# Three of six groups of identity products in the first stage left out

**Profile.** One profiled execution on the slowest core, in us unless ns is written; L12 is line 12 of the kernel. 1 busy time (PEld: TensorE's weight loads), 2 busy tenths in 40 slices (PEclk: granted clock), 3 DMA queues, 4 the chain that ended last, 5 costly groups with the idle time before them and its releaser, 6 DMA issues.

```text
span 389.9 us, 6177 instructions; the slowest of 8 cores (385.0 to 389.9 us)
## 1 busy us (share of the span) xinstructions
PE 348.6 (89%) x2358; PEld 245.7 (63%) x2358; DVE 231.4 (59%) x502; ACT 205.2 (53%) x365; POOL 125.6 (32%) x152
## 2 busy tenths in 40 slices
PE   7686988999999998989987899989788998899995
PEld 7445465767587777855443357979533443589994
DVE  1459187876578676278986645473489880153321
ACT  2362824665655555534546555546404778745452
POOL 4232732200001044746232226556400000055653
PEclk9999999999999999999999999999999999999999
DMA  7997000000050000810000000007300000000000
GB/s 198 305 260 215 0 2 1 0 2 0 1 71 2 0 0 22 190 32 4 1 4 1 2 0 3 0 2 185 59 0 3 3 5 3 3 0 15 2 2 13
DMA packets 14345, 15.68 MB, mean 40 GB/s; under 512 B 1542, under 2 KB 11318, under 8 KB 14070
## 3 DMA queue, kind: packets, MB, share of 16 engines
q1 hardware_dynamic: 13884, 14.82, 14.9%
q10 hardware_dynamic: 432, 0.47, 0.5%
HBM read 12.61 MB, written 2.67 MB: 39 GB/s over the span
## 4 chain that ended last, share of the span: by engine, by line
PE 44%; DVE 16%; ACT 11%; issue 6%; DMA 4%; POOL 4%; SPq 1%; POOLq 0%; DVEq 0%
PE ps L807 7%; PE ps L809 6%; PE ps L808 6%; PE ps L844 4%; DVE negp L1528 4%; DMA q_all<-qd 4%; PE ps L1011 3%; PE ps L846 3%; PE ps L845 3%; ACT h_hi L1197 3%; PE ps L922 3%; DVE hid L1462 3%; PE ps L979 2%; DVE ps L1522 2%; POOL h_lo L683 2%
## 5 line engine op out<-in xcount | busy, mean ns | idle before, releaser
L683 POOL TENSOR_TENSOR h_lo<-hid,h_hi 128x512 fp32r<-128x512 f32 x64 | 82.1, 1286 | 124.7 <-ACT h_hi L1197 124.7
L1191 ACT ACTIVATE sg<-ps 128x512 f32<-128x512 f32 x88 | 52.7, 599 | 80.9 <-PE ps L809 80.5
L807 PE MATMUL ps<-xn_hi,w_hi 128*128 128x512 f32 (+1 forms) x256 | 92.9, 363 | 2.0 <-DVE hid L1462 1.3
L1462 DVE TENSOR_TENSOR hid<-sg,ps 128x512 f32<-128x512 f32 x88 | 60.0, 681 | 50.9 <-PE ps L809 49.5
L808 PE MATMUL ps<-xn_lo,w_hi 128*128 128x512 f32 (+1 forms) x256 | 86.6, 338 | 0.0
L809 PE MATMUL ps<-xn_hi,w_lo 128*128 128x512 f32 (+1 forms) x256 | 86.4, 337 | 0.0
L1197 ACT CAST h_hi<-hid 128x512 fp32r<-128x512 f32 x96 | 58.9, 614 | 12.3 <-DVE hid L1462 11.4
L807 PEld LDWEIGHTS ps<-xn_hi,w_hi 128*128 128x128 f32 x256 | 48.3, 189 | 16.7 <-issue 7.2
L809 PEld LDWEIGHTS ps<-xn_hi,w_lo 128*128 128x128 f32 x256 | 48.4, 189 | 5.5
L808 PEld LDWEIGHTS ps<-xn_lo,w_hi 128*128 128x128 f32 x256 | 48.5, 189 | 5.2 <-issue 1.2
L844 PE MATMUL ps<-h_hi,w_hi 128*128 128x512 f32 (+1 forms) x128 | 46.8, 365 | 4.7 <-POOL h_lo L683 3.5
(11 more groups left out here) (168 smaller groups left out, 429.5 us busy)
## 6 DMA issues: line engine op xcount, KB each, us to landing
w_raw<-in_Wg SPq DMA_DIRECT2D x4, 512.0 KB, 10.3
w_raw<-in_Wu SPq DMA_DIRECT2D x4, 512.0 KB, 8.0
w_raw<-in_Wd SPq DMA_DIRECT2D x4, 512.0 KB, 10.4
k_all<-kd SPq DMA_DIRECT2D x4, 256.0 KB, 4.6
kd<-k_part SPq DMA_DIRECT2D x2, 384.0 KB, 3.0
q_all<-qd SPq DMA_DIRECT2D x4, 192.0 KB, 6.6
x<-in_hidden SPq DMA_DIRECT2D x2, 256.0 KB, 6.1
rinv<-in_rinv SPq DMA_DIRECT2D x1, 512.0 KB, 9.9
```

The source lines that it names most:

```text
L683: g.tensor_tensor(h_lo[:, k % H_BUFS, :], hid[:, k % 4, :], h_hi[:, k % H_BUFS, :].bitcast(F32), ALU.subtract).then_inc(f["hlo"], 1)
L807: pe.matmul(dst[:, at], w_hi[m][:, w], x_hi[:, tok], start=True, stop=False)
L1191: a.activation(sg[:, k % 2, :], gate_bank(k), ACT.Silu).then_inc(f["gated"], 1)
L1462: v.tensor_tensor(hid[:, k % 4, :], sg[:, k % 2, :], up_bank(k), ALU.mult).then_inc(f["prod"], 1)
```

**Starting point.**

| | before |
|---|---|
| time, median of 3 runs | 391.0 us (389.28 to 392.4) |
| profiled execution | 391.7 us |
| its span on the slowest core (core 5) | 389.9 us |
| spans of cores 0 to 7 | 389.0, 385.0, 385.4, 389.2, 385.6, 389.9, 387.8, 385.0 us |
| mean granted TensorE clock of cores 0 to 7 | 0.991, 0.991, 0.995, 0.990, 0.996, 0.991, 0.991, 0.996 |
| TensorE busy | 348.6 us (89% of the span) |
| VectorE, ScalarE, GpSimdE busy | 231.4, 205.2, 125.6 us |
| first product of the expert stage starts (core 5) | 54.90 us |

**Reference program.**

```python
x = L0_attn_a_hidden_states                       # 4 x 1024 x 128, float32
x = x + attn_a(_layernorm(x))                     # first stage, below
x = x + ffn(_layernorm(x))                        # 8 experts, 128 -> 512 -> 128, silu(x@wg) * (x@wu) @ wd
x = x + attn_b(_layernorm(x))                     # 16 heads of 8, alibi, causal softmax
x = x + ffn(_layernorm(x))

# attn_a
x = x + conv(_ln(x))                              # 4 taps, 4 groups
h = _ln(x)
q, k, v = h @ Wq.T + bq, h @ Wk.T + bk, h @ Wv.T + bv
pooled_q = cumsum(q) / scale                      # along the sequence, scale = 1, 2, 3, ...
pooled_k = cumsum(pooled_q * k) / scale
x = x + pooled_k * v
h = gelu(_ln(x) @ Wb.T + bb) @ Wu.T + bu
return x + h
```

**Patch.** Entries 2, 3 and 4 of `WARM_FIRST` become 0: the 8 products ahead of T9 of half 0, the 13 ahead of T10 of half 0, and the 8 ahead of v of half 1 are not issued. The groups at the start (20), behind the first T1 (5) and ahead of the expert stage (4) stay.

```diff
-WARM_FIRST = (20, 5, 8, 13, 8, 4)
+WARM_FIRST = (20, 5, 0, 0, 0, 4)
```

**After the run.** Slower: a run takes 0.61% more time than it did.

| | before | after |
|---|---|---|
| time, median (9 runs each) | 391.0 us (389.3 to 392.5) | 394.0 us (391.8 to 394.8) |
| profiled execution | 391.7 us | 393.7 us |
| spans of cores 0 to 7 | (table above) | 389.7, 391.9, 390.8, 389.5, 390.5, 387.8, 390.8, 390.6 us |
| mean granted clock of the cores | 0.990 to 0.996 | 0.971 to 0.986 |

Ratio 1.0061, 95% interval 1.0032 to 1.009: slower by 0.6%, or 2.4 us between the means (3.0 us between the medians).

What follows compares the result with a forecast made beforehand. It took the first stage to be bound by TensorE's chain with VectorE, the products off the path: 0 us saved, one low-clock stretch (1.7 us) and a little more added, 391.0 + 2.0 = 393.0 us, range 389.8 to 396.3 us.

Steps and rivals of the forecast that it cites:

- The main cause that it named: First stage: longer TensorE idle lowers the clock; T10 and the products behind it, including four up products (3.60 us), run slower.
- The groups save nothing by themselves: First stage: all three groups end before TensorE's waits for VectorE do, so leaving out the 29 products saves 0 us.
- strongest way to the other side: Ahead of T10, clock already low: 13 products take 6.1 us, delaying T10 by 2.4; about 389 us if that core sets time.
- One low stretch and a little more, 2.0 us: Behind the two longer gaps: 3.4 us at half clock loses 1.7 us; with a little more, 2.0 us added.
- The third gap costs nothing: Ahead of the second half's v: idle grows from 0.62 to 2.6 us, given no cost.
- The reason given for it: Gap ahead of the second half's v: it is shorter and eight products remain soon behind it, hence no cost.
- The sum: Whole kernel: 391.0 us plus 2.0 us for low clock in the first stage, 393.0 us.
- within 1%: Whole kernel: time changes by at most 1% either way, chance 0.62.

**Why the prediction was right in its time, and where its steps failed.**

The forecast was 393.0 us (389.8 to 396.3) from a time of 391.0 us; measured were 394.0 us, by the ratio of the means +0.6%. The main cause that it named holds: without the products TensorE stands idle for 3.9, 3.3 and 2.4 us, its clock falls from 2.4 to 1.2 GHz, and the work behind the gaps that sets the end runs slower. On one core the four up products took 5.21 instead of 3.60 us. From T9 (the transposes behind the first missing group) to the expert stage it took 24.4 instead of 22.1 us in the mean of the cores, 2.3 us. The time was right, in part by luck: wrong steps and an omission stand behind it.

- **"The groups save nothing by themselves": right where the clock is high.** In the kernel before, on six of eight cores, TensorE still waited for VectorE behind the groups ahead of T9 and T10 (T10 is the next set of transposes), and T9 to T10 was 4.8 us. On the two cores with a low clock there it was 5.5 and 5.7 us: the 13 products held T10 up, which the prediction had as its strongest way to the other side, but by 0.6 to 0.9 us and not 2.4, since the clock was low for only a part of them. With the 8 products ahead of T9 alone left out, three cores ran most of them low, and T9 to T10 was 6.6 to 6.7 us, up to 1.9 us more than at the high clock.
- **"One low stretch and a little more, 2.0 us": the size of the term was off twice.** In the low stretches that began between 28 and 56 us the clock was low for 6.8 to 17.1 us, 12.4 us in the mean of the cores, and not 3.4 us or a little more. But low clock costs only where TensorE is busy on the path, and much of it fell into the gaps: 12.4 us of half speed cost 2.3 us and not 6.2.
- **"The third gap costs nothing": wrong, though by little.** With the 8 products ahead of the second half's v alone left out, the clock fell behind an idle time of 2.41 us on all six cores compared, and the stage was 0.2 us longer in the mean, 0.4 us against cores of the kernel before with no low clock there. The reason given for it was wrong too: the group that stays behind it is four products, which are eight records, not eight products.
- **What was missed is half of the loss or more.** The sum ended with the first stage. On one chip, the change added 1.9 us there (22.0 to 23.9) and 2.5 us behind it (332.1 to 334.6). At the exchange of the second half's rows through memory, some 260 us into the kernel, it took 5.4 to 6.0 us instead of 4.1 to 4.7 from the first store to the first load, TensorE waited 1.2 to 2.4 us for the query rows, and then its clock fell a second time. With 58 matmuls and 58 weight loads fewer in TensorE's program, the load of a program block that had begun 4.0 to 4.8 us ahead of these stores began 2.8 to 3.2 us behind the first of them. That this block slows them is the best reading of eleven profiles, not shown by one that moved it alone. With 24 more products ahead of the expert stage instead, the exchange stayed at 4.1 to 4.4 us on four of six cores, but that part of the profile was 1.6 us longer all the same, so a share of plain delay in the later loss is not ruled out.
- **Why the time came out near all the same.** The first two profiles differ by 2.3 us in the stage and by 2.3 us behind it, but T9 itself came 1.5 us earlier, and the slowest core was up by 2.0 us (389.9 to 391.9). So the 2.0 us of the sum met a loss that it did not describe, less a gain that is not the change's. That tells of one pair of profiles. On another chip the ratio was 1.013 (1.0085 to 1.0175), outside "within 1%" by its middle value; why it was 1.0061 in the first measurement is not shown.

The main cause of the measured outcome is therefore the missing groups ahead of T9 and T10: they bring 1.9 to 2.3 us in the first stage by the low clock, and 2.3 to 2.5 us at the later exchange by a way that stays open. With these two out and the third kept, the mean core span was 389.9 us, against 390.0 us for the whole change and 386.7 us for the kernel before on the same chip.

**What to carry to other kernels.**

In this kernel a product that keeps TensorE's clock up is worth what the work behind the gap loses at half speed, and costs nothing while the wait it fills ends later. Size it by the time at the lower clock, too, since there it runs longer (5.14 instead of 3.07 us for 13 products here) and may itself hold up what follows. And when instructions are taken out anywhere, compare the DMA traffic of every later stage that waits for memory, not only the stage that was changed: here the load of one program block moved by about 7.5 us against the stores 200 us behind the change.

**What the runs showed of the hardware that was not expected.**

- An idle time of 2.4 us ahead of v brought the clock down on six of six cores where the other groups stood, but on four, two and two of eight in the three profiles of the whole change. The 2.10 us ahead of T9 in the kernel before left it high on six of eight.
- Two neighbouring cores that began the same exchange within about 1 us needed 4.7 to 5.7 us from the first store to the first load, and 4.1 to 4.4 us when they began 2.2 us or more apart (kernel before, three profiles, counted from each core's own first instruction).
- In the kernels where the load of a 16 KB program block began about 3 us behind the first store, the exchange took 5.4 to 6.0 us on all 32 cores, however far apart the neighbours were.
